# A two-layer graph network: the stage between the two edge stages is woven, tile by tile, into the second one

## The chip, the cores and the metric

The program runs on one core of a Trainium2 chip, in fp32. The metric is the device time of one execution in microseconds. The core has TensorE (PE; its weight loads are listed as PEld), VectorE (DVE), ScalarE (ACT), GpSimd (POOL) and SyncE (SP); each runs its own instructions in order, and they meet through semaphores. Transfers are issued from the queues of SP, ACT and POOL.

## What is computed

A node table `x` (6250 nodes, 64 scalars and 32 vectors of three, 160 floats) passes two message layers over the same 206250 edges (33 a node), which are sorted by `dst`. Cut to what matters here:

```python
h = relu(layernorm(x))
# layer 0: gather h[src] per edge, weight by an edge network, sum by dst
o_s = agg_s @ lin2_ws * a / sqrt(96)
o_v = einsum('nci,cd->ndi', agg_v, lin2_wv) * a / sqrt(128)
pre = (sc_s + o_s, sc_v + o_v)
x = x + concat(silu(pre_s[:, :64]), sigmoid(pre_s[:, 64:96]) * pre_v)
h = relu(layernorm(x))
# layer 1: messages from h[dst] times edge_attr_4, summed by src
msgs = tp(h[dst], edge_attr; wm000, wm011, wm101, wm110) + lin(h[dst]; lm0, lm1)
agg = segment_sum(msgs, src)
out = x_after_layer_0 + (h + tp(h, agg; wu000, wu011, wu101, wu110) + lin(h; lu0, lu1))
```

The part between the layers, from `o_s` to the products of `h` with the message weights, is the middle stage below.

## The kernel before

`build` runs its stages one after the other. Nodes come in 49 tiles of 128, edges in 404 groups of 4 x 128; four groups make an iteration, 101 in all (`EIT`).

1. `input_nodes`: layer norm and first products of all node tiles; it also sets up where edges go, and tests that the edges fit the fast path. `BAD` counts what doesn't; with `BAD > 0` the slow `general_edges` would run, which here it doesn't.
2. `messages_by_window`, the first edge stage, writes sums by node into the table T (2.5 KB a node) in DRAM.
3. `middle_nodes` (L692) takes seven batches of seven tiles. Per tile it loads a row of T (`tables`, L755), gathers its blocks into AG (ScalarE L814 to L818, VectorE L934 to L940), transposes AG on TensorE (`turn`, L876), copies the result into AT (L824), multiplies with lin2's weights (`lin2`, L883 and L885) and adds onto SC (`add_sc`, L947). Per batch it does the sigmoid (L828), gate, residual sum and layer norm, with a square root on ScalarE (L832). Then, per tile, it transposes H (`turn_h`, L893 and L894), copies it into HS and HV (L843, L844), multiplies with the message weights (`messages`, L901 and L902), copies the products into YT (ScalarE L851 and L852, VectorE L1000 and L1002) and stores X0, X1 and Y (L778).
4. `second_by_window` (L1012), the second edge stage. Per two groups (`half`, from SP's queue) it loads a window of 128 rows of Y per group (L1095), which rank nodes the edges have (L1096) and edge attributes (L1099). Per group VectorE marks 100 bins (`bins_of`, L1253), TensorE counts ranks and running totals (`ranks`, `totals`, L1197 to L1206; `hits` on VectorE, L1277, between them), ScalarE copies the attributes into a PSUM bank pA (`attributes`, L1169), VectorE forms one-hot weights (`onehots`, L1284), TensorE multiplies them with the window (`messages`, L1215, four fp32 matmuls), ScalarE copies the result (L1144), VectorE finishes the places (`places`, L1291 to L1301) and POOL scatters 4 x 128 rows into the table M (L1120). From iteration `CUT` = 51 on, each iteration also sums one node tile's part out of what the first half scattered: two loads on ScalarE's queue (`load`, L1162), two selects on VectorE (L1269), twenty matmuls (`sums`, L1238) and a copy (`taken_out`, L1149).
5. `sums_transposed` adds the second half's part and transposes; `update_nodes` (L1500) does the last tensor product: seven iterations of sixteen steps, in which `turn` and `output` of the iteration before stand in seven consecutive steps.

The order of the work on each engine is written out by hand. In the second edge stage `groups` (L1062) calls `each(now, earlier)` per group, so a group's second part is woven with the next group's first. TensorE's order is:

```python
def each(now, earlier):
    if earlier:
        totals(q, g, 0); ranks(q, g, 1); totals(q, g, 1)
    if now:
        ranks(q, g, 0)
        messages(q, i, k, g)
```

On ScalarE a group's `attributes` stand ahead of the `messages` copy of the group before. `half(i, k)` waits until the messages of that buffer's earlier groups are done.

Of the kernel before, what the change touches and what calls it, by code (L numbers as in the profile page):

```python
# [4 lines left out]
FP32 = mybir.dt.float32  # L5
# [6 lines left out]
P = 128  # L12
# [147 lines left out]
def input_nodes(nc, io, scratch, SC, X, BAD, rel, delta, attr, bucket, slot, lane):  # L160


    with ExitStack() as ctx:
# [21 lines left out]
        up = sb("w_up", [P, GROUPS])  # L185
# [7 lines left out]
        links, first_set = sem("w_links"), sem("w_first_set")  # L193
# [15 lines left out]
        def _(sp):  # L209
# [3 lines left out]
            sp.dma_start(base[:, :], io["dst_first"].to_broadcast([P, GROUPS])).then_inc(dst_in, 16)  # L213
            for a0, a1 in ((0, 96), (96, 101)):
                sp.dma_start(rdst[a0:a1, :, :], io["dst_row"].rearrange("(a b) (c e) -> a (b c) e", b=2, c=2)[a0:a1, :, :]).then_inc(dst_in, 16)
# [101 lines left out]
        def _(dve):  # L317
# [47 lines left out]
            def window(u):  # L365

                if u == 0:
                    starts = base[:, :].unsqueeze(2).to_broadcast([P, GROUPS, GT])
                    dve.wait_ge(dst_in, 64)
# [8 lines left out]
                elif u == 2:  # L378
                    dve.wait_ge(first_set, 1)
                    dve.wait_ge(delta_ready, 1)  # L380
                    nc.vector.tensor_scalar(up[:, :], delta[:, :], 0.0, None, ALU.is_ge).then_inc(links, 1)
# [310 lines left out]
def middle_nodes(nc, io, scratch, SC, RES):  # L692
# [4 lines left out]
    with ExitStack() as ctx:  # L697
# [39 lines left out]

        def run(eng, body):

            for i in range(3):  # L740
                body(i, True, i >= 1, i >= 2)
            with eng.Fori(3, NIT) as i:
                body(i, True, True, True)
            body(NIT, False, True, True)
            body(NIT + 1, False, False, True)

        @blk.sync
        def _(sp):
            def tables(i, tiles):
                for u in tiles:  # L750

                    if not (isinstance(i, int) and i == 0):
                        sp.wait_ge(combined, (i - 1) * NSUB + u + 1)
                        sp.wait_ge(copied, (i - 1) * NSUB + u + 1)
                    sp.dma_start(TT[:, u, :], t_rows[:, bass.ds(i * NSUB + u, 1), :].rearrange("p o d -> p (o d)")).then_inc(t_in[u], 16)  # L755

            tables(0, range(2))
            sp.dma_start(a[:, :], io["node_lane"]).then_inc(a_in, 16)
            sp.dma_start(l2s[:, :], io["lin2_ws"]).then_inc(w_in, 16)
            sp.dma_start(l2v[:, :], io["lin2_wv"]).then_inc(w_in, 16)  # L760
            sp.dma_start(ws[:, 0:64], io["wm000"]).then_inc(w_in, 16)
            sp.dma_start(ws[:, 64:128], io["lm0"]).then_inc(w_in, 16)
            sp.dma_start(ws[:, 128:160], io["wm011"]).then_inc(w_in, 16)
            sp.wait_ge(w_zeroed, 1)
            for k in range(3):
                r = slice(V * k, V * k + V)
                sp.dma_start(wv[r, V * k:V * k + V], io["wm101"]).then_inc(w_in, 16)
                sp.dma_start(wv[r, 96 + V * k:96 + V * k + V], io["lm1"]).then_inc(w_in, 16)
                sp.dma_start(wv[r, 192 + S * k:192 + S * k + S], io["wm110"]).then_inc(w_in, 16)

            def rows(i, part):
                first, end = (0, 4) if part == 0 else (4, NSUB)
                sp.wait_ge(ht_ready, i * NSUB + end)
                store_block(sp, scratch["X0"], 2, i, part, HS[:, :, :].rearrange("p t n -> p (t n)"), xt_out[part])
                store_block(sp, scratch["X1"], 3, i, part, HV[:, :, :].rearrange("p t n -> p (t n)"), xt_out[part])
                sp.wait_ge(y_act, i * NSUB + end)
                sp.wait_ge(y_dve, i * NSUB + end)
                sp.dma_start(y_rows[:, bass.ds(i * NSUB + first, end - first), :], YT[:, first:end, :]).then_inc(y_out[part], 16)  # L778

            def body(i):  # L780
                for part, tiles in ((0, range(4)), (1, range(4, NSUB))):
                    if not (isinstance(i, int) and i < 3):
                        rows(i - 3, part)
                    tables(i, tiles)

            tables(0, range(2, NSUB))
            body(1)
            body(2)
            with sp.Fori(3, NIT) as i:
                body(i)  # L790
            for i in range(NIT - 3, NIT):
                for part in range(2):
                    rows(i, part)
            for part in range(2):
                sp.wait_ge(y_out[part], 16 * NIT)
                sp.wait_ge(xt_out[part], 16 * 5 * NIT)

        @blk.gpsimd
        def _(pool):
            nc.gpsimd.memset(wv[:, :], 0.0).then_inc(w_zeroed, 1)  # L800
            identity(nc, pool, ident[:, :], id_ready)
            nc.gpsimd.memset(YT[:, :, :], 0.0).then_inc(y_zeroed, 1)
# [4 lines left out]
        @blk.scalar  # L807
        def _(act):
            def aggregates(i, u):
                k = u % 2  # L810
                t_loaded(act, i, u)

                wait_from(act, turned, before(i, u))
                nc.scalar.activation(AG[:, k, 0:S], TT[:, u, 0:S], ACT.Copy)  # L814
                for x in range(3):
                    first, step = column(1 + x, W2[0]), column(1 + x, W2[1]) - column(1 + x, W2[0])
                    nc.scalar.activation(blocks(AG[:, k, :], 96 + P * x, V, 2, V), blocks(TT[:, u, :], first, step, 2, V), ACT.Copy)
                nc.scalar.activation(blocks(AG[:, k, :], 160, 128, 3, V), blocks(TT[:, u, :], S, V, 3, V),  # L818
                                     ACT.Copy).then_inc(copied, 1)

            def transposed(i, u):
                act.wait_ge(turned, i * NSUB + u + 1)
                wait_from(act, o_done, before(i, u))
                nc.scalar.activation(AT[:, u % 2, :, :], pT[:, :, :], ACT.Copy).then_inc(at_ready, 1)  # L824

            def gates(i):
                act.wait_ge(pre_ready, (i + 1) * NSUB)
                nc.scalar.activation(gate[:, :, :], SC[:, bass.ds(i * NSUB, NSUB), 0:96], ACT.Sigmoid).then_inc(gate_ready, 1)  # L828

            def root(i):  # L830
                act.wait_ge(var_ready, i + 1)
                nc.scalar.activation(stat[:, 2, :], stat[:, 1, :], ACT.Sqrt, bias=eps[:, :],  # L832
                                     scale=1.0 / D).then_inc(std_ready, 1)

            def transposed_h(i, u):
                n, k = i * NSUB + u, u % 2
                act.wait_ge(ht_done, n + 1)

                if u in (0, 3):
                    wait_from(act, xt_out[u // 3], 16 * 5 * i)  # L840
                if u == 0:
                    wait_from(act, y_done, n)
                nc.scalar.activation(HS[:, u, :], pTH[0:S, 0, :], ACT.Copy)  # L843
                nc.scalar.activation(HV[:, u, :], pTH[0:96, 1, :], ACT.Copy).then_inc(ht_ready, 1)  # L844

            def vector_parts(i, u):
                k = u % 2
                act.wait_ge(y_done, i * NSUB + u + 1)
                if u in (0, 4):
                    wait_from(act, y_out[u // 4], 16 * i)  # L850
                nc.scalar.activation(blocks(YT[:, u, :], 3 * D + S, D, 2, 96), blocks(pYv[k][:, :], 0, 96, 2, 96), ACT.Copy)  # L851
                nc.scalar.activation(blocks(YT[:, u, :], 0, D, 3, S), blocks(pYv[k][:, :], 192, S, 3, S),  # L852
                                     ACT.Copy).then_inc(y_act, 1)

            def body(i, lin2, norm, messages):
                weave([(aggregates, i, 0, lin2), (transposed, i, 1, lin2), (transposed_h, i - 2, 1, messages),
                       (vector_parts, i - 2, 2, messages), (lambda i, u: root(i) if u == 4 else None, i - 1, 2, norm)])
                if lin2:
                    gates(i)

            act.wait_ge(eps_set, 1)
            act.wait_ge(y_zeroed, 1)
            run(act, body)

        @blk.tensor
        def _(pe):
            pe.wait_ge(id_ready, 2)
            pe.wait_ge(w_scaled, 7)

            def turn(i, u):  # L870
                n, k = i * NSUB + u, u % 2
                pe.wait_ge(copied, n + 1)
                pe.wait_ge(combined, n + 1)
                wait_from(pe, at_ready, n)
                for j, c in enumerate((0, 96, 224, 352)):
                    last = nc.tensor.transpose(pT[:, j, :], AG[:, k, c:c + P], ident[:, :])  # L876
                last.then_inc(turned, 1)
# [11 lines left out]
            def turn_h(i, u):  # L889
                if u == 0:  # L890
                    pe.wait_ge(h_ready, i + 1)
# [1207 lines left out]
```

## Time and profile before

| | us |
|---|---|
| median of three runs (7208.1, 7282.17, 7295.88) | 7282.17 |
| the profiled execution | 7301.87 |
| its span | 7300.0 |

Busy in the span: PE 4741.9 us (65%), PEld 2811.6, DVE 3692.8 (51%), POOL 3491.2 (48%), ACT 986.1 (14%). The span in 40 slices of 182.5 us begins like this; a digit is a busy share in tenths, PEclk is the granted clock of TensorE in tenths of full speed:

```
PE   6777777777777777769444444444444454477999
POOL 1555555555555554520455555555555555403554
PEclk9788888888888888865666666667777777798999
```

Slices 1 to 17 are the input and first edge stage, 18 and 19 the middle stage, 20 to 35 the second edge stage, and the rest the sums and the update. A busy time is a sum over stages with different limits. "Idle before" and the waits name what released an engine; "issue" is time in which the engine waited for nothing that the profile shows, and "remote" is a release whose source the profile cannot place on a line.

### The profile page before, as it was taken

What the parts mean: (1) busy time and instruction counts of PE and PEld (TensorE: products, weight loads), DVE (VectorE), ACT (ScalarE), POOL (GpSimd) and SP (SyncE); (2) the same over time, 40 slices, a digit from 0 to 9 for tenths busy, and PEclk for the clock granted to TensorE, in tenths of its full rate; (3) what the DMA queues carried; (4) which work ended last, traced back from release to release, by engine and by line L of the source; (5) the groups of instructions that cost most, each with busy time, mean ns of one, the idle gap of its engine ahead of it and who ended that gap; (6) DMA issues with size and microseconds to landing.
All of it is one profiled execution on the core that took longest, in us unless ns stands there. A gap on an engine that the chain in (4) does not pass through costs nothing. (4 is left out here: it accounts for less than half of the span.)

```text
span 7300.0 us, 109361 instructions
## 1 busy us (share of the span) xinstructions
PE 4741.9 (65%) x31082; PEld 2811.6 (39%) x31082; DVE 3692.8 (51%) x10254; ACT 986.1 (14%) x2620; POOL 3491.2 (48%) x3385
## 2 busy tenths in 40 slices
PE   6777777777777777769444444444444454477999
PEld 3333333333333333346333333334333344362333
DVE  6454445455444544445444444444444444446887
ACT  1000000000000000024211111111111111100000
POOL 1555555555555554520455555555555555403554
PEclk9788888888888888865666666667777777798999
DMA  5444444444444444434444444445555555597775
GB/s 180 127 126 127 128 134 128 128 130 126 127 127 132 131 127 127 127 97 136 131 122 112 120 120 117 114 125 167 167 171 165 166 171 166 178 383 225 234 240 179
DMA packets 513460, 1102.13 MB, mean 151 GB/s; under 512 B 115531, under 2 KB 297757, under 8 KB 500212
## 3 DMA queue, kind: packets, MB, share of 16 engines
q1 hardware_dynamic: 276966, 694.28, 30.4%
q0 software_dynamic: 158672, 282.68, 13.5%
q10 hardware_dynamic: 77730, 124.02, 5.2%
q8 instruction: 51, 0.84, 0.0%
q14 instruction: 41, 0.33, 0.0%
HBM read 716.03 MB, written 384.59 MB: 151 GB/s over the span
## 5 line engine op out<-in xcount | busy, mean ns | idle before, releaser
L528 POOL DMA_INDIRECT e_g<-h_table,e_src x1616 | 1531.9, 948 | 1471.7 <-DVE e_pr L103 988.7
L1120 POOL DMA_INDIRECT m_table<-e_ms,e_rows x1616 | 1590.5, 984 | 1253.0 <-issue 809.7
L103 DVE TENSOR_TENSOR e_pr<-e_pW,e_g 128x128 f32<-128x128 f32 (+1 forms) x4848 | 1051.3, 294 | 1492.7 <-remote 1354.2
L620 PE MATMUL e_pS<-e_pr,e_st 128*32 128x160 f32 x12928 | 1008.0, 342 | 665.4 <-issue 660.8
L1205 PE MATMUL e_pR<-e_bin,e_rest 128*128 128x200 bf16 x808 | 245.1, 303 | 1520.8 <-DVE e_hit L1277 1031.1
L620 PEld LDWEIGHTS e_pS<-e_pr,e_st 128*32 128x32 f32 x12928 | 513.9, 120 | 1264.7 <-issue 1228.1
L1277 DVE TENSOR_TENSOR e_hit<-e_pR,e_bin 128x200 f32<-128x200 f32 x808 | 293.3, 363 | 1241.5 <-remote 1006.5
L607 PE MATMUL e_pW<-e_fc,e_hid 128*128 128x448 f32 x1616 | 780.3, 607 | 40.5 <-issue 39.9
L1215 PE MATMUL e_pM<-e_yw,e_oh 128*128 128x160 f32 x3232 | 772.8, 402 | 7.9 <-DVE e_oh L1284 7.9
L1205 PEld LDWEIGHTS e_pR<-e_bin,e_rest 128*128 128x128 bf16 x808 | 83.9, 104 | 1697.0 <-DVE e_hit L1277 1128.9
L1215 PEld LDWEIGHTS e_pM<-e_yw,e_oh 128*128 128x128 f32 x3232 | 668.0, 266 | 14.1 <-issue 8.2
L1144 ACT ACTIVATE e_ms<-e_pM 128x640 f32<-128x640 f32 x404 | 284.0, 703 | 1757.6 <-DMA n_wv<-in_sc_wv 930.7
L607 PEld LDWEIGHTS e_pW<-e_fc,e_hid 128*128 128x128 f32 x1616 | 357.8, 228 | 414.5 <-issue 367.2
L1607 POOL TENSOR_TENSOR u_z<-u_rep,u_a 128x1344 f32<-128x1344 f32 x112 | 342.3, 3056 | 336.0 <-DVE u_z L1631 336.0
L556 ACT ACTIVATE e_w<-e_pS 128x160 f32<-128x160 f32 x404 | 123.3, 305 | 2360.8 <-DMA n_wv<-in_sc_wv 1561.0
L1284 DVE SCALAR_TENSOR_TENSOR e_oh<-e_rel,e_node,e_pA 128x512 f32<-128x512 bf16 x404 | 299.3, 741 | 128.2 <-issue 79.3
L598 PE MATMUL e_pH<-e_es,e_fc 128*128 128x512 f32 x404 | 320.9, 890 | 22.2 <-DMA e_es<-in_es 19.9
L628 PE MATMUL e_pS<-e_w,e_cy 128*128 128x160 f32 x806 | 283.4, 440 | 66.6 <-issue 59.6
L1709 PE MATMUL u_pU<-u_z,u_w 128*64 128x448 f32 x1568 | 323.4, 550 | 2.1 <-POOL u_z L1607 1.1
L1169 ACT ACTIVATE e_pA<-e_attr 128x512 f32<-128x512 f32 x404 | 241.5, 598 | 531.4 <-DMA e_attr<-in_attr_row 398.3
L1631 DVE TENSOR_TENSOR u_z<-u_rep,u_a 128x1792 f32<-128x1792 f32 x112 | 226.9, 2026 | 87.5 <-DMA u_rep<-x_table 43.2
L1253 DVE TENSOR_TENSOR e_bin<-e_bins,bucket_kept 128x400 bf16<-128x400 f32 x404 | 231.8, 574 | 69.2 <-DMA m_table<-e_zero 45.8
(192 smaller groups left out, 5588.8 us busy)
## 6 DMA issues: line engine op xcount, KB each, us to landing
m_table<-e_zero SPq DMA_DIRECT2D x100, 1610.0 KB
e_mb<-m_table ACTq DMA_DIRECT2D x98, 805.0 KB
n_mb<-m_table SPq DMA_DIRECT2D x98, 805.0 KB
u_rep<-x_table SPq DMA_DIRECT2D x112, 672.0 KB
e_attr<-in_attr_row SPq DMA_DIRECT2D x202, 320.0 KB
e_es<-in_es SPq DMA_DIRECT2D x202, 256.0 KB
e_rel<-rel_row SPq DMA_DIRECT2D x202, 256.0 KB
u_rep<-x_table SPq DMA_DIRECT2D x112, 448.0 KB
```

The costliest lines, as they stand in the source:

```text
L103: mult = lambda o, a, b: nc.vector.tensor_tensor(o, a, b, ALU.mult)
L528: nc.gpsimd.indirect_dma_start(G[:, 2 * k + g, t, :], None, scratch["H0"], bass.IndirectOffsetOnAxis(ap=src[:, k, tile:tile + 1], axis=0)) ...
L598: nc.tensor.matmul(pH[:, :], fc1[:, :], es[:, k, :], start=True, stop=True).then_inc(hid_done, 1)
L607: nc.tensor.matmul(pW[pair][:, :], hid[:, k, P * pair:P * pair + P], fc2[:, :], start=True, stop=True).then_inc(w_done, 1)
L620: last = nc.tensor.matmul(pS[g][WIN * c:WIN * c + WIN, :], ST[:, k, GT * g + t, c, :], taken(pr, c), start=(t == 0), stop=False, skip_grou ...
L1120: nc.gpsimd.indirect_dma_start(scratch["M"], bass.IndirectOffsetOnAxis(ap=rows[:, j, t:t + 1], axis=0), MS[:, j, t, :], None).then_inc(sen ...
L1205: nc.tensor.matmul(both_tiles, rest[:, :], pair(g, half), start=False, stop=True, skip_group_check=True)
L1215: last = nc.tensor.matmul(pM[g][:, t // 2, D * (t % 2):D * (t % 2) + D], OH[:, g, P * t:P * t + P], YW[:, k, g, :], start=True, stop=True)
L1277: nc.vector.tensor_tensor(HIT[:, t, :], pR[:, :, :], BIN[:, g, t, :], ALU.mult).then_inc(hit_ready, 1)
L1284: nc.vector.scalar_tensor_tensor(OH[:, g, :], rel[:, k, g, :], node[:, :], pA[g][:, :], ALU.is_equal, ALU.mult).then_inc(oh_ready, 1)
L1607: nc.gpsimd.tensor_tensor(Z1[:, n % 4, :, :], REP[:, n % RING, 0:3, :], A1[:, hb, :, :], ALU.mult).then_inc(z1_ready, 1)
L1709: nc.tensor.matmul(pU0[hb][half, :], w, z, start=(q == 0 and m < 2), stop=(q == QS - 1 and m == 6), skip_group_check=True)
```

## The change

- `middle_nodes` now has all its work under `general`, which runs it only with `BAD > 0`. The node tiles are worked in `second_by_window` instead. Iteration I has node tile I and the edge groups of iteration I - 3 (`AHEAD`); so three iterations have a tile and no groups, 46 have both, two (`MIDDLE`) end the last tiles, and the second half has none. The loop is unrolled over seven tiles.
- A tile's steps stand between the groups j = 0 to 3: transposes at the end of j = 0, lin2 and `turn_h` of the tile before at the end of j = 1, the messages matmuls at the end of j = 3, and their copies at the start of the next j = 0. The square root stands at the start of j = 0 and the sigmoid at the end of j = 2, each for one tile.
- lin2 takes the transposed row of T as it is: five transposes, five accumulating matmuls of 128 x 192, with weights folded on the host; the gather into AG goes.
- SP waits for a tile's Y store ahead of the first `half` that reads it, and issues per tile a Y store, a table load, and every third or fourth tile five stores of X0 and X1. T and Y rows have three places each, in the memory that the second half uses for its part sums.
- pA has one buffer where it had two; two PSUM banks are shared by the nodes and the part sums. The part sums are written over SC.
- `input_nodes` also tests that no edge window is ahead of the node tiles (`bound`), which counts into `BAD`.
- `update_nodes` does `turn` and `output` in every second step, and the four small matmuls with `l0` and `l1` in steps 2 to 5 of a half instead of its last.

```diff
-            body(0, 0)
-            with eng.Fori(1, CUT) as i:
+            for u in range(2 * NSUB):
+                body(u - AHEAD if u >= AHEAD else None, 0, tile=(u // NSUB, u % NSUB))
+            with eng.Fori(2, NIT) as m:
+                for u in range(NSUB):
+                    body(NSUB * m + u - AHEAD, 0, tile=(m, u))
+            for u in range(MIDDLE):
+                body(TILES + u - AHEAD, 0, tile=(NIT, u))
+            with eng.Fori(TILES + MIDDLE - AHEAD, CUT) as i:
                 body(i, 0)
...
+            def tile(m, u, i):                                 
+                there, mt, ut = back(m, u, AHEAD)
+                if there:
+                    sp.wait_ge(y_out[PLACE[ut]], 16 * nth(mt, ut))
+                    for k in range(2):
+                        half(i, k)
+                there, mt, ut = back(m, u, 2)
+                if there:
+                    messages_out(mt, ut)
+                there, mt, ut = back(m, u, -2)
+                if there:
+                    table(mt, ut)
...
-                wait_from(act, oh_ready, q - 1)
-                nc.scalar.activation(pA[g][:, :], attr[:, k, g, :], ACT.Copy).then_inc(a_done, 1)
+                wait_from(act, oh_ready, q)
+                nc.scalar.activation(pA[:, :], attr[:, k, g, :], ACT.Copy).then_inc(a_done, 1)
...
+            def nodes(m, u, j, late):
+                I = NSUB * m + u
+                if j == 0 and not late:
+                    there, mt, ut = back(m, u, 1)
+                    if there:
+                        act.wait_ge(var_ready, I)
+                        nc.scalar.activation(stat[:, 2:3], stat[:, 1:2], ACT.Sqrt, bias=eps[:, :], scale=1.0 / D).then_inc(std_ready, 1)
+                    there, mt, ut = back(m, u, 2)
+                    if there:
+                        act.wait_ge(y_done, I - 1)
...
+                        nc.scalar.activation(blocks(yt, 0, D, 3, S), blocks(p_vectors, 192, S, 3, S), ACT.Copy).then_inc(y_act, 1)
+                elif j == 0 and back(m, u, 0)[0]:
+                    act.wait_ge(turned, I + 1)
+                    nc.scalar.activation(AT[:, 0:4, :], p_first, ACT.Copy)
+                    nc.scalar.activation(AT[:, 4, :], p_last, ACT.Copy).then_inc(at_ready, 1)
+                elif j == 1 and late:
...
+                        act.wait_ge(ht_done, I)
...
+                        nc.scalar.activation(HV[:, ut, :], p_turned[0:96, 1, :], ACT.Copy).then_inc(ht_ready, 1)
+                elif j == 2 and late and back(m, u, 0)[0]:
+                    act.wait_ge(pre_ready, I + 1)
+                    nc.scalar.activation(gate[:, :], SC[:, bass.ds(I, 1), 0:96].rearrange("p o d -> p (o d)"), ACT.Sigmoid).then_inc(gate_ready, 1)
...
+            def nodes(m, u, j, late):
+                I = NSUB * m + u
+                if not late:
+                    return
+                if j == 0 and back(m, u, 0)[0]:
+                    pe.wait_ge(t_in[PLACE[u]], 16 * nth(m, u))
...
+                    for c in range(5):
+                        last = nc.tensor.transpose(p_first[:, c, :] if c < 4 else p_last, TT[:, PLACE[u], P * c:P * c + P], ident[:, :])
+                    last.then_inc(turned, 1)
+                elif j == 1:
+                    if back(m, u, 0)[0]:
+                        pe.wait_ge(at_ready, I + 1)
+                        for c in range(5):
+                            last = nc.tensor.matmul(p_lin, AT[:, c, :], w2[:, c, :], start=(c == 0), stop=(c == 4), skip_group_check=True)
+                        last.then_inc(o_done, 1)
+                    if back(m, u, 1)[0]:
+                        pe.wait_ge(h_ready, I)
+                        nc.tensor.transpose(p_turned[0:96, 1, :], H[:, S:D], ident[:, :])
+                        nc.tensor.transpose(p_turned[0:S, 0, :], H[:, 0:S], ident[:, :]).then_inc(ht_done, 1)
+                elif j == 3 and back(m, u, 1)[0]:
+                    _, mt, ut = back(m, u, 1)
+                    pe.wait_ge(ht_ready, I)
...
+                    nc.tensor.matmul(p_scalars, HS[:, ut, :], ws[:, :], start=True, stop=True, skip_group_check=True).then_inc(y_done, 1)
...
+                elif j == 2 and not late and now:
+                    dve.wait_ge(o_done, I + 1)
+                    nc.vector.scalar_tensor_tensor(row(SC, I), p_lin, a[:, bass.ds(I, 1)], row(SC, I), ALU.mult, ALU.add).then_inc(pre_ready, 1)
+                elif j == 3 and now:
...
+                    if not late:
+                        dve.wait_ge(gate_ready, I + 1)
...
```

## Rows read from the trace of the kernel before

**Rows 1.** Timeline at stage borders: start us, us, engine, line, operation, [idle before].

```profile
3199.15 1.00 SPq L755 DMA_DIRECT2D n_t<-t_table  x2
...
3496.18 0.39 SPq L778 DMA_DIRECT2D y_table<-n_y  x1
...
3503.08 1.80 POOL L1124 MEMSET e_attr<- 128x2048 f32 x1 [298.20 <-POOLq L118]
...
3515.09 2.47 PE L1215 MATMUL e_pM<-e_yw,e_oh 128*128 128x160 f32 x8 [7.92 <-DVE e_oh L1284]
```

**Rows 2.** Busy us by window: PE, PEld, DVE, ACT, POOL PEclk, DMA share, GB/s.

```profile
3200.00:3500.00 300.00, 256.63 (x882) 190.94 (x882) 146.95 (x493) 133.30 (x519) 4.88 (x2) 0.52 0.40 135
4000.00:4200.00 200.00, 92.15 (x480) 77.44 (x480) 91.49 (x240) 39.77 (x90) 115.17 (x119) 0.66 0.43 119
5200.00:5400.00 200.00, 94.87 (x728) 78.42 (x728) 93.07 (x238) 39.01 (x91) 110.55 (x111) 0.77 0.57 167
6800.00:7200.00 400.00, 400.00 (x2239) 127.18 (x2238) 347.13 (x235) 8.83 (x18) 210.91 (x69) 1.00 0.74 236
```

**Rows 3.** Rank reduces (L1291) of both halves: count, duration ns, first and last start.

```profile
L1291 DVE TENSOR_REDUCE e_rank_of<-e_hit x202: 570/570/571, 3518.5 to 4882.1; 128x4 f32<-128x400 f32 x101
...
L1291 DVE TENSOR_REDUCE e_rank_of<-e_hit x187: 570/570/571, 4985.7 to 6327.3; 128x4 f32<-128x400 f32 x187
```

**Rows 4.** Timeline of one cycle, first half: start us, us, engine, line, operation.

```profile
4060.84 0.57 DVE L1291 TENSOR_REDUCE e_rank_of<-e_hit 128x4 f32<-128x400 f32 x1
...
4061.34 2.47 PE L1215 MATMUL e_pM<-e_yw,e_oh 128*128 128x160 f32 x8
...
4061.94 0.96 POOL L1120 DMA_INDIRECT m_table<-e_ms,e_rows  x1 [2.06 <-issue]
...
4064.74 0.57 DVE L1291 TENSOR_REDUCE e_rank_of<-e_hit 128x4 f32<-128x400 f32 x1
...
4065.22 1.32 PE L1215 MATMUL e_pM<-e_yw,e_oh 128*128 128x160 f32 x8
...
4074.60 0.96 POOL L1120 DMA_INDIRECT m_table<-e_ms,e_rows  x1 [0.30 <-issue]
...
4077.86 0.37 DVE L1277 TENSOR_TENSOR e_hit<-e_pR,e_bin 128x200 f32<-128x200 f32 x1 [7.43 <-remote]
```

**Rows 5.** Timeline of two rank reduces in the second half.

```profile
5243.20 0.57 DVE L1291 TENSOR_REDUCE e_rank_of<-e_hit 128x4 f32<-128x400 f32 x1
...
5246.35 0.57 DVE L1291 TENSOR_REDUCE e_rank_of<-e_hit 128x4 f32<-128x400 f32 x1
```

**Rows 6.** Waits, first half (3515 to 4875): us in total, times, longest.

```profile
DVE e_hit L1277 <- remote: 451.7, 132, 7.4
```

**Rows 7.** POOL's scatters, same stretch: busy us, mean ns, idle before.

```profile
L1120 POOL DMA_INDIRECT m_table<-e_ms,e_rows x798 | 771.7, 967 | 598.3 <-issue 391.3 <-DVE e_rows L1301 206.3 <-ACT e_ms L1145 0.6
```

**Rows 8.** Middle stage by line, 49 tiles: count, busy us, mean ns, idle.

```profile
L876 PE MATMUL n_pT<-n_ident,n_ag 128*128 128x128 f32 x196 | 52.4, 422 | 52.1 <-DVE n_ag L940 32.0 <-ACT n_ag L818 19.2 <-issue 1.0
...
L901 PE MATMUL n_pYs<-n_ws,n_hs 64*128 64x160 f32 x98 | 43.0, 539 | 0.0
...
L902 PE MATMUL n_pYv<-n_wv,n_hv 96*128 96x384 f32 x98 | 78.5, 903 | 0.0
...
L824 ACT ACTIVATE n_at<-n_pT 128x512 f32<-128x512 f32 x49 | 29.1, 593 | 20.9 <-PE n_pT L876 20.4
```

**Rows 9.** Timeline of ScalarE at a table load in the middle stage.

```profile
3319.06 0.33 ACT L852 ACTIVATE n_y<-n_pYv 128x192 f32<-128x192 f32 x1
3319.40 1.28 ACT L832 ACT_TABLE_LOAD   x1
3320.70 0.30 ACT L832 ACTIVATE n_stat<-n_stat,n_eps 128x7 f32<-128x7 f32 x1
```

**Rows 10.** DMA issues in the middle stage: count and KB each.

```profile
n_t<-t_table SPq DMA_DIRECT2D x28, 320.0 KB
...
y_table<-n_y SPq DMA_DIRECT2D x5, 1600.0 KB
```

More of the change, by code:

```diff
@@ L736, in middle_nodes, with general @@
         blk = ctx.enter_context(nc.Block())
+        def general(eng, run):
+            with eng.If(eng.value_load(BAD[0:1, 0:1], min_val=0, max_val=EPAD + P * GROUPS) > 0):
+                run()
         def run(eng, body):
@@ L748, in _ @@
         def _(sp):
[L749 to L758, printed above, removed]
@@ L792, in _ @@
                 for part in range(2):
[L793 to L796, printed above, removed]
+                    sp.wait_ge(y_out[part], 16 * NIT)
+                    sp.wait_ge(xt_out[part], 16 * 5 * NIT)
+            general(sp, all_tiles)
         @blk.gpsimd
         def _(pool):
-            nc.gpsimd.memset(wv[:, :], 0.0).then_inc(w_zeroed, 1)
-            identity(nc, pool, ident[:, :], id_ready)
@@ L821, in transposed @@
[L821 to L833, printed above, removed]
@@ L865, in _ @@
+            general(act, all_tiles)
         @blk.tensor
         def _(pe):
[L867 to L877, printed above, removed]
@@ L879, in lin2 @@
-            def lin2(i, u):
-                k = u % 2
-                pe.wait_ge(at_ready, i * NSUB + u + 1)
-                wait_from(pe, pre_ready, before(i, u))
-                nc.tensor.matmul(pO[k][:, 0:96], AT[0:96, k, 0, :], l2s[:, :], start=True, stop=True)
-                for j in range(3):
-                    last = nc.tensor.matmul(pO[k][:, 96 + V * j:128 + V * j], AT[:, k, 1 + j, :], l2v[:, :],
-                                            start=True, stop=True)
-                last.then_inc(o_done, 1)
@@ L1015, in second_by_window, with nth @@
+            general(dve, all_tiles)
+MIDDLE = 2
+AHEAD = 3
+PLACE = (0, 1, 0, 1, 0, 1, 2)
+def nth(m, u):
+    return 3 * m + u // 2 + 1 if u < NSUB - 1 else m + 1
+def second_by_window(nc, io, scratch, BAD, bucket, slot, lane, SC, RES, PART):
     with ExitStack() as ctx:
@@ L1107, in run @@
                 sp.wait_ge(attr_zeroed, 1)
-                iterate(sp, EIT, lambda i: [half(i, k) for k in range(2)])
+                for u in range(NSUB):
+                    tile(0, u, u - AHEAD if u >= AHEAD else None)
+                with sp.Fori(1, NIT - 1) as m:
+                    for u in range(NSUB):
+                        tile(m, u, NSUB * m + u - AHEAD)
+                for u in range(NSUB + MIDDLE):
+                    tile(NIT - 1 + u // NSUB, u % NSUB, TILES - NSUB + u - AHEAD)
+                for k, times in enumerate((3, 3, 1)):
+                    sp.wait_ge(y_out[k], 16 * times * NIT)
+                with sp.Fori(TILES + MIDDLE - AHEAD, EIT) as i:
+                    for k in range(2):
+                        half(i, k)
+                for part in range(2):
+                    sp.wait_ge(xt_out[part], 16 * 5 * NIT)
             fast(sp, run)
@@ new lines, in run @@
+            def run():
+                act.dma_start(w2[:, :, :].rearrange("p c d -> p (c d)"), io["lin2"]).then_inc(w_in, 16)
+                act.dma_start(w2s[:, :], io["lin2_scale"]).then_inc(w_in, 16)
+                act.dma_start(a[:, :], io["node_lane"]).then_inc(w_in, 16)
+                act.dma_start(ws[:, :], io["message_ws"]).then_inc(w_in, 16)
+                act.dma_start(wv[:, :], io["message_wv"]).then_inc(w_in, 16)
+                act.wait_ge(eps_set, 1)
+                act.wait_ge(y_zeroed, 1)
+                groups(act, each, part, load, nodes)
```

609 lines of the change are left out of this document (406 added, 203 removed).

## The prediction

> **What bounds the kernel now.** I read the borders of the stages in the timeline first, then the busy time by stage, the pace of the second edge stage, one of its cycles, and its waits. One profiled execution took 7301.9 us; the sum below is made against it. The median of the runs shown is 7282.2, 20 us less, which I take off at the end.
>
> The stages run one after the other. The middle stage begins at 3199.15 with its first table load; the second edge stage's first instruction stands at 3503.08, its first message matmul at 3515.09 [rows 1]. So the middle takes 303.9 us, with no scatter under it and TensorE busy 257 of 300 us at a granted clock of 0.52, near the lower of its levels, 1.2 GHz [rows 2].
>
> In the second edge stage no engine is full: in 200 us of its first half TensorE is busy 92, VectorE 91, ScalarE 40 and POOL 115 us [rows 2]. One rank reduce (L1291) marks a group. The first half's 201 intervals from 3518.5 to 4882.1 give 6.78 us a group, 27.1 an iteration of four groups; the second half's 186 give 7.21 and 28.9 [rows 3]. POOL spends 771.7 us on 798 scatters there, 0.97 each [rows 7]; with 0.30 between them sixteen take 20.2 us, so POOL is idle 7 us of 27.
>
> What fills the 27 us shows in one cycle [rows 4]. Two groups follow each other in 3.90 us (reduces at 4060.84 and 4064.74). Then the hit product of the next group waits 7.43 us for something "remote", a completion of TensorE, up to 4077.86, while POOL issues eleven scatters without a break, the first at 4061.94, the last ending at 4075.6. So the loop of the engines (ranks, hits, totals, one-hots, messages) is short and is held up behind a burst. The wait rows have 451.7 us of this over the first half, 9.0 an iteration [rows 6]. Without the hold a group takes 3.15 us when the clock is up [rows 5] and 3.9 when it is down; I take 3.7, so 14.8 an iteration.
>
> **The change, part by part.** The middle stage goes: -303.9. A shell of it stays (a register test and barriers on each engine); between its last store issue at 3496.18 and the next stage's first instruction lie 6.9 us [rows 1], and I keep 4 for it. That makes -300.
>
> Three iterations with node work and no groups stand ahead (AHEAD is 3). Tile 0 needs its table row, transposes, lin2, gate, norm, turn, messages and its Y store before the first half-load of edges may start, as SP now waits for that store. Three chains of about 11 us (the exposures below without the waits of the groups), some 6 for the store to land and, as now, 8 from the load's issue to the first message, make about 47 us from the stage's start to the first message, where it is 12.0 now: +35, between +25 and +50.
>
> Forty-seven iterations grow by some x. Work added per tile on TensorE, from the middle's rows [rows 8]: five transposes where four take 52.4/49 = 1.07 us, so 1.3; lin2 as five matmuls of 192 columns (four of 160 take 1.32 us at the higher clock and 2.47 at the lower [rows 4], so 2.0 to 3.7), 2.8; two transposes of H, 0.8; messages (43.0 + 78.5)/49 = 2.5 at the lower clock, 2.2 mixed. These 7.1 us stand in program order between the groups and delay what is behind them: totals, ranks and messages, for which VectorE and ScalarE wait. Between the steps stand copies that the next step or the next group's attributes wait for: the transposed table 0.59 and 0.3 [rows 8], HS and HV 0.6, sqrt with its table load 1.28 + 0.30 and two Y copies 0.66 [rows 9], gate and norm about 1.1 in view, and eight hand-offs between engines at 0.2 (the last two are estimates; 0.1 more on each hand-off is 0.8). Together 13.5. The engines' loop is 14.8 + 13.5 = 28.3 us, and POOL's 20.2 lie under it.
>
> What comes late next are completions behind scatters. At 7 us a group, the four scatters of a group (5 us) no longer join into bursts of eight and more, and in the cycle shown the second group still ran while the burst was 3 us old (reduce at 4064.74, burst from 4061.94). So of today's 9.0 I leave 0.7 a group, 2.7. That gives 31.0: x = 3.9. Below, the nearest row is the second half, which carries a tile's part sums in each iteration (twenty matmuls, two loads, two selects) and is 1.7 us slower than the first [rows 3]; no row excludes that x is 0, as the second half has the clock at 0.77 against 0.66 [rows 2]. Above, all of the 9.0 stays: 37.3, x = 10.2. I take 3.9, nearer to the lower row, because the groups spread out.
>
> SP's queue: a table row of 320 KB and a Y store of 400 KB (1600 for four tiles) per iteration [rows 10] come ahead of a half-load, and five X stores after every third or fourth tile. The store's wait, for a tile's Y copies, ends at an iteration's beginning; the half-load behind it is due when two groups are through, so I count nothing. Uncovered, 720 KB at the middle's mean of 135 GB/s [rows 2] are 5.3 us an iteration, inside the range.
>
> pA becomes one buffer: a group's attribute copy waits for the one-hots before it. The two take some 1.3 us (an estimate: both are 512 columns wide, like the 0.59 copy [rows 8]) in a loop of 3.7, so nothing; uncovered, 0.59 over the second half's 200 groups, 118 us. Part sums in SC, the extra test in the input stage and five weight loads on ScalarE's queue cost under 2 us.
>
> Sqrt and sigmoid now alternate per tile: two table loads where there were two per seven tiles. One takes 1.28 us; the copy before it ends at 3319.39 and the root starts at 3320.70 [rows 9]. One is in the 13.5; sigmoid's is hidden where ScalarE waits for lin2's sum, and costs 60 us over 47 tiles where it doesn't. The Trainium skill (ScalarE: Activation LUTs, What ACT_TABLE_LOAD costs) adds a drain of about 1.38 us to every switch, which speaks against the change; by it the sum would be 2 x 1.38 x 47 = 130 us higher, an estimate from that page. The trace does not agree: no such gap stands on either side of the load.
>
> Update: turns, outputs and four small matmuls move to other steps. TensorE is busy 400 of 400 us there at clock 1.00 and VectorE 347 [rows 2]; TensorE's work stays the same: 0, within 10 either way.
>
> **Sum.** -300 + 35 + 47 x 3.9 (183) = -82: 7301.9 - 82 = 7220, and less 20 for the median, 7200.
>
> **Rivals.** Each is -265 + 47x, less 20. The first: node work hides as the part sums do, x = 1.7, -185, 7097. For it: POOL and the other engines have idle time, and the nearest stage did just this. Against it: part sums have one step on TensorE and one hand-off back per iteration, a node tile has four of each, and groups queue behind them.
>
> The second ends on the other side: completions stay held behind scatters for today's 9.0 us an iteration, on top of the longer loop: 37.3 us, x = 10.2, +214, 7496. It is slower by over 2% from x = 8.8 (35.9 us an iteration) on. For it: the hold is in every cycle now, and four more completions per tile can be caught. Against it: it takes long bursts, and those need a loop quicker than POOL.
>
> The third: the edge windows outrun the node tiles, the new test sets BAD, and the general path runs, far slower than before. A group has 512 edges at 33 per node, 15.5 nodes, so an iteration moves on by 62 nodes while the tiles move by 128: next to excluded.
>
> **How the numbers follow.** About 2% (146 us) is what a measurement of this kernel can tell from no change: x under 2.5 (29.6 us) is faster, x over 8.8 slower. The forecast, with x from 2.5 to 8.8, has 0.42; the first rival, with all smaller x, 0.36; the second 0.20; the third 0.02. So faster 0.36, same 0.42, slower 0.22. The range goes from x = 0.7 (7050) to x = 9.9 (7480), and leaves out some of the first and half of the second and third rival.
>
> **What would show it.** In the profile after: reduces 7.7 to 7.8 us apart in the iterations with a tile and 7.2 in the second half; the first message 47 us after the stage's start; "remote" waits at the hit product well under 9 us an iteration, with POOL's bursts at four scatters; table loads of 1.28 us without a gap; update as long as before. Bursts of eight and more with waits of 7 us would show the second rival, reduces under 7.4 us apart the first. What would make it wrong altogether is TensorE's clock: at the lower level alone the loop is 4 x 3.9 + 15.5 = 31 us before any hold, at the higher about 25.

## The result, and the profile after

| | before | after |
|---|---|---|
| median of ten runs each, us | 7282.4 | 7115.9 |
| profiled execution, us | 7301.9 | 7114.9 |
| span, us | 7300.0 | 7113.1 |

The ratio is 0.9774, with a 95% interval from 0.9746 to 0.9802: 2.3% faster. It is clearly faster than before, but the interval reaches across the border of 2% that the prediction drew. The prediction had 7200 and a range from 7050 to 7480.

The timeline at the stage borders, to be read against [rows 1]: the first edge stage's last store issue, the second edge stage's first instruction, its first message matmul.

```profile
3191.92 3.96 ACTq L567 DMA_DIRECT2D t_table<-e_w  x2
3211.09 0.39 ACTq L1336 DMA_DIRECT2D e_w<-in_lin  x1
...
3254.92 2.47 PE L1380 MATMUL e_pM<-e_yw,e_oh 128*128 128x160 f32 x8 [1.77 <-DVE e_oh L1483]
```

The middle stage is gone, and 43.8 us (12.0 before) pass between the second edge stage's first instruction and its first message.

The rank reduces of the iterations with a tile, then those of the second half; the form is that of [rows 3].

```profile
L1490 DVE TENSOR_REDUCE e_rank_of<-e_hit x185: 570/570/571, 3260.6 to 4562.2; 128x4 f32<-128x400 f32 x185
...
L1490 DVE TENSOR_REDUCE e_rank_of<-e_hit x193: 570/570/571, 4744.9 to 6140.6; 128x4 f32<-128x400 f32 x193
```

184 intervals in 1301.6 us are 7.07 us a group, 28.3 an iteration; before it was 27.1. The second half has 192 in 1395.7, 7.27 and 29.1, hardly more than the 28.9 of before.

Busy time by window, for [rows 2]: the first twelve iterations with a tile, the later ones, the second half, the update.

```profile
3260.00:3600.00 340.00, 196.50 (x959) 165.94 (x959) 170.01 (x525) 108.30 (x247) 179.82 (x180) 0.70 0.48 132
3600.00:4560.00 960.00, 542.77 (x2939) 456.00 (x2940) 527.85 (x1636) 341.42 (x764) 542.57 (x553) 0.77 0.52 144
4740.00:6130.00 1390.00, 662.13 (x4949) 546.09 (x4948) 639.98 (x1631) 270.62 (x624) 765.76 (x765) 0.76 0.57 166
6600.00:7000.00 400.00, 400.00 (x2164) 125.73 (x2162) 334.25 (x228) 8.82 (x18) 201.95 (x66) 1.00 0.71 226
```

TensorE's granted clock is up where node work was added: 0.70 and 0.77 in the first two windows, against 0.66 [rows 2]; over the whole of these iterations it is 0.75, over the first half before 0.68. In the update TensorE is as full as before (400 of 400 us), but goes through 2164 instructions where it went through 2239: each iteration takes 97.1 us, where it took 93.8 (the starts of its first matmul of a step, 80 steps apart, over five).

The waits for something "remote" in the iterations with a tile (3260 to 4562), for [rows 6]:

```profile
ACT e_at L1320 <- remote: 109.3, 11, 11.2
...
DVE e_shared L1527 <- remote: 73.2, 20, 7.1
ACT e_shared L1316 <- remote: 66.3, 20, 6.7
DVE e_hit L1476 <- remote: 65.0, 23, 5.1
```

At the hit product 65.0 us are left, 1.4 an iteration where it was 9.0. The others are completions of the node tile's own matmuls (its transposes; its message products, for which two engines wait at once). POOL's unbroken runs of scatters were 66 times eight long, 26 times four and 8 times twelve in the first half before; with a tile they are four in 84 cases, eight in 34 and twelve in 7 (counted from POOL's instructions with under 0.6 us between). In the second half, which has no tiles, "remote" waits at the hit product still come to 505.5 us.

The difference of the two profiled executions, 187 us, adds up from the traces: the first edge stage ends 5.5 later; from its last store's end to the first message 265.7 less (59.0 against 324.7); to the first reduce 2.2 more; the first half 51.0 more (1435.3 against 1384.3); the second half 5.6 more; from the last reduce to the update's first step 7.2 less; the update and end 21.5 more.

### The profile page after: what moved, and what is told of

Same layout as the page of the kernel before. It is cut to its first block and busy times, and to the rows that moved or that the text cites. A ratio compares the mean times of both kernels' runs of the same rounds, so it can differ in the third digit from the quotient of the medians.

```text
span 7113.1 us, 108835 instructions
## 1 busy us (share of the span) xinstructions
PE 4722.2 (66%) x31229; PEld 2811.4 (40%) x31229; DVE 3698.8 (52%) x10504; ACT 1080.9 (15%) x2593; POOL 3503.9 (49%) x3384
## 3 DMA queue, kind: packets, MB, share of 16 engines
q0 software_dynamic: 158672, 282.68, 13.9%
## 5 line engine op out<-in xcount | busy, mean ns | idle before, releaser
L1380 PEld LDWEIGHTS e_pM<-e_yw,e_oh 128*128 128x128 f32 x3232 | 650.1, 260 | 7.4 <-issue 2.2
L670 DVE TENSOR_TENSOR e_st<-e_pK,attr_kept 128x1024 f32<-128x1024 f32 x202 | 247.4, 1225 | 31.9 <-remote 4.1
```

Of the source, the lines that this page charges most:

```text
L1380: last = nc.tensor.matmul(pM[g][:, t // 2, D * (t % 2):D * (t % 2) + D], OH[:, g, P * t:P * t + P], YW[:, k, g, :], start=True, stop=True)
```

## The experiments

Ratios are against the kernel before on the same chip, so they are compared with 0.9774. Paces come from the starts of the rank reduces in each trace, as above; "an iteration" without more is one with a tile.

### The update as before

```diff
-                        if n % 2 and n > 1 and not (isinstance(i, int) and i == 0):
-                            output(i - 1, (n - 3) // 2)
+                        if 3 <= n < 3 + NSUB and not (isinstance(i, int) and i == 0):
+                            output(i - 1, n - 3)
...
-                if q in (3, 4, 5):
...
+                if q == QS - 1:
...
+                    for c in quarter:
...
```

> The changed kernel with update_nodes as it was before, all else as changed. In the traces the update takes 97.1 us an iteration after the change and 93.7 before. Theory A (the three l1 matmuls stand in three steps now and no longer overlap: 39.2 us where 13.3 were): the 20 us come back, 7116 - 20 = 7096, 93.7 us an iteration. Rival B (turns and outputs in every second step cost it): the same 20 us here, told apart by the next run. Rival C (the update is as long as before and something ahead of it, such as later transfers, costs it): 7116, 97 us an iteration.

Measured: 0.9739 (0.9704 to 0.9774), 94.0 us an update iteration. The interval overlaps the changed kernel's own, so the update's pace in the trace is what decides. Rival C falls: the loss is in the update itself.

### The three l1 matmuls in one step

```diff
-                if q in (3, 4, 5):
-                    r = slice(V * quarter[q - 3], V * quarter[q - 3] + V)
-                    nc.tensor.matmul(pU1[r, :], l1[r, :], NV[r, hb, :], start=False, stop=False, skip_group_check=True)
+                if q == 3:
+                    for c in quarter:
+                        r = slice(V * c, V * c + V)
+                        nc.tensor.matmul(pU1[r, :], l1[r, :], NV[r, hb, :], start=False, stop=False, skip_group_check=True)
```

> The changed kernel with its three l1 matmuls together in step 3 of a half instead of in steps 3, 4 and 5; turns and outputs stay spread. Theory A: the l1 matmuls take about 13 us again, the update 93.7 us an iteration, 7096 in all. Rival B (the spread turns cost it): no gain, 97 us an iteration, 7116.

Measured: 0.9719 (0.9683 to 0.9755), 93.6 us an update iteration. Theory A holds and B falls: turns and outputs are still spread here. TensorE's timeline has the l1 matmuls of one step, first in the changed kernel (three such rows in each half of an iteration):

```profile
6728.51 0.93 PE L1990 MATMUL u_pU<-u_nv,u_l 32*32 32x448 f32 x2
...
6734.98 0.93 PE L1990 MATMUL u_pU<-u_nv,u_l 32*32 32x448 f32 x2
...
6741.58 0.93 PE L1990 MATMUL u_pU<-u_nv,u_l 32*32 32x448 f32 x2
```

and in this run:

```profile
6732.81 0.95 PE L1991 MATMUL u_pU<-u_nv,u_l 32*32 32x448 f32 x6
```

Six instructions side by side take 0.95 us, and two alone take 0.93: each uses 32 rows and 32 columns of the array (the 32*32 of the rows), and those of one step overlap. Over the stage it is 39.2 us against 13.3, as it was before; the rows are those of the kernel before, the changed kernel and this run:

```profile
L1740 PE MATMUL u_pU<-u_nv,u_l 32*32 32x448 f32 x84 | 13.3, 546 | 0.0
...
L1990 PE MATMUL u_pU<-u_nv,u_l 32*32 32x448 f32 x84 | 39.2, 546 | 0.0
...
L1991 PE MATMUL u_pU<-u_nv,u_l 32*32 32x448 f32 x84 | 13.3, 546 | 0.0
```

### One buffer for pA, in the kernel before

```diff
-        pA = [ctx.enter_context(nc.psum_tensor(f"e2_pA{k}", [P, GT * P], FP32)) for k in range(2)]
+        pA = ctx.enter_context(nc.psum_tensor("e2_pA", [P, GT * P], FP32))
...
-                wait_from(act, oh_ready, q - 1)
+                wait_from(act, oh_ready, q)
...
```

> The kernel before with one PSUM buffer pA instead of two, nothing else. Forecast of the prediction: no cost, 7282, 27.1 us an iteration in the first half and 28.9 in the second. Rival: the attribute copy comes into the loop, 0.3 to 0.6 us a group over 404 groups, 7400 to 7520.

Measured: 0.9995 (0.9965 to 1.0025), 27.0 us an iteration in the first half and 28.4 in the second. It costs nothing that can be told.

### One scatter of four, before and after

Both kernels with this edit, and the waits for scatters counting one instead of four. They leave three quarters of the messages out of the sums, and each was timed in one execution, so their paces are read and not their times:

```diff
-                for t in range(GT):
+                for t in range(1):
                     nc.gpsimd.indirect_dma_start(
```

> The kernel before with one scatter of four per group in the second edge stage (three quarters of the messages are left out of the sums); everything ahead of the scatters is as before. Theory H (an iteration's 27.1 us are 14.8 us of engine loop and some 12 of completions held behind bursts): without bursts of eight the hold goes, 15 to 18 us an iteration, no 'remote' wait at the hit product. Rival L (the loads of the halves or the engines' own waits set the 27): 24 to 27 us.

> The changed kernel with one scatter of four per group (three quarters of the messages are left out of the sums). The prediction's terms, 14.8 + 13.5 of the node tile's work in line, give 28.3 us an iteration even without scatters. Reading M (the trace after shows gaps between rank reduces that put the node's work in line at about 10): 24 to 25 us. Reading N (the node's work hides in the holds, and there is little of it in line): under 21 us.

The rank reduces of the first half, kernel before:

```profile
L1291 DVE TENSOR_REDUCE e_rank_of<-e_hit x205: 569/570/571, 3498.8 to 4367.2; 128x4 f32<-128x400 f32 x103
```

and of the iterations with a tile, changed kernel:

```profile
L1490 DVE TENSOR_REDUCE e_rank_of<-e_hit x186: 570/570/571, 3245.7 to 4288.9; 128x4 f32<-128x400 f32 x186
```

These are 4.26 us a group, 17.0 an iteration, and 5.64, 22.6. In neither is there a "remote" wait left, that is a hold: a wait for a completion that comes late behind scatters. So theory H holds: of the 27.1 us before, 10.1 went with the scatters. But the 17.0 are not the engines' loop alone. In the run of the kernel before, ScalarE's attribute copy still waits for a load of attributes, and VectorE's one-hots wait for that copy (waits from 3500 to 4370):

```profile
ACT e_pA L1169 <- DMA e_attr<-in_attr_row: 296.4, 64, 6.7
...
DVE e_oh L1284 <- ACT e_pA L1169: 158.2, 50, 4.7
```

The second row is 3.1 us an iteration, so the loop alone is about 13.9 (an estimate: 17.0 - 3.1). In the changed kernel's run no wait for such a load is left in the iterations with a tile. So the node tile makes an iteration without holds longer by 22.6 - 17.0 = 5.6 us, and its own work in line, the part that other work does not cover, is at most about 22.6 - 13.9 = 8.7: the difference fills the wait for the load. Neither is 13.5; reading M's 24 to 25 was too high as well, and reading N's 21 too low.

With scatters the holds are 28.3 - 22.6 = 5.7 after and 10.1 before: of the 5.6 us that the tile adds, 4.4 are paid by shorter holds. Fewer scatters also relieve the transfers, and TensorE's granted clock was higher in these runs (0.80 and 0.82, against 0.68 and 0.75 with all scatters), so 10.1 and 5.7 are what scatters cost in all: holds, traffic and clock.

The second halves of both take 22.5, 5.5 more than 17.0, where with scatters the second half was 1.8 slower than the first. That is mostly no work in line: from 4500 to 5480, in the run of the kernel before, the one-hots wait 327.7 us for attribute copies, 7.5 an iteration, and the copies 490.3 us for their loads.

### Without the sigmoid

```diff
-rearrange("p o d -> p (o d)"), ACT.Sigmoid).then_inc(gate_ready, 1)
+rearrange("p o d -> p (o d)"), ACT.Copy).then_inc(gate_ready, 1)
```

> The changed kernel with a copy in place of the sigmoid of the gates, so that ScalarE stays with sqrt's table and loads none per tile (the gates are left out of the computation). In the trace after, sqrt's load stands in a wait, sigmoid's 1.28 us right ahead of the next group's attributes. Account by these rows: 49 x 1.28 = 63 us less, 7050 on the chip of the changed kernel's first runs. By both loads in line: 125 us less. By the page's drain on top of both, 260 less. Rival H (the time is in the holds, POOL takes it up): under 20 us less.

Measured: 0.9784 (0.9719 to 0.9849, from two executions), 28.2 us an iteration against 28.3. The gates are left out of this computation. No table is loaded per tile any more and next to nothing is gained: the interval lies above 0.969, which the 63 us of the first account would make, and the pace allows 0.1 us an iteration. In the changed kernel ScalarE's timeline shows where the two loads stand:

```profile
3820.44 0.20 ACT L1268 ACTIVATE e_ms<-lane_kept 128x4 f32 x1
3820.66 1.28 ACT L1333 ACT_TABLE_LOAD   x1
3821.96 0.28 ACT L1333 ACTIVATE e_gate<-sc_kept 128x96 f32 x1
...
3823.48 1.28 ACT L1310 ACT_TABLE_LOAD   x1
3827.84 0.29 ACT L1310 ACTIVATE e_stat<-e_stat,e_eps 128x1 f32<-128x1 f32 x1 [3.07 <-issue]
```

Sqrt's lies in a wait of ScalarE. Sigmoid's is followed at once by its function, and what it delays is caught up where the loop is held anyway; that last part is argued from the run's equal time, not seen in a row.

### Two waits on POOL

```diff
+                def nodes(m, u, j, late):
+                    I = NSUB * m + u
+                    if late or (isinstance(m, int) and I < AHEAD):
+                        return
+                    if j == 2 and back(m, u, 1)[0]:
+                        pool.wait_ge(y_done, I)
+                    if j == 3 and u < NSUB - 1 and back(m, u, -1)[0]:
+                        pool.wait_ge(turned, I + 2)
...
```

This came from one hold of the changed kernel's first iterations. POOL's first and last scatter of twelve, TensorE's last transpose, and the copy that needs it:

```profile
3420.86 1.29 POOL L1241 DMA_INDIRECT m_table<-e_ms,e_rows  x1 [2.23 <-DVE e_rows L1500]
...
3430.97 0.42 PE L1419 MATMUL e_pZ<-e_ident,e_shared 128*128 128x128 f32 x1
...
3435.27 0.96 POOL L1241 DMA_INDIRECT m_table<-e_ms,e_rows  x1 [0.30 <-issue]
...
3438.58 0.60 ACT L1320 ACTIVATE e_at<-e_pX 128x512 f32<-128x512 f32 x1 [11.16 <-remote]
```

The transposes end at 3431.39, the burst at 3436.23, and the copy starts at 3438.58: 7.2 us after its data, 2.3 after the burst.

> The changed kernel with two waits added on POOL, nothing taken away: ahead of the third group's scatters in an iteration for the message products of the node tile, ahead of the fourth's for the transposes of the next tile. Theory H (what costs in the iterations with a tile are TensorE completions held behind bursts of scatters, and POOL is idle 8 of 28 us): the copies that wait for these two completions come 2 to 5 us earlier, an iteration takes 25 to 27 us instead of 28.3, the first twelve lose their 30, 6990 to 7060 in all. Rival S (POOL's own time decides; each wait is added to it): 1.5 to 3 us more an iteration, 7180 to 7260.

Measured: 0.9725 (0.9689 to 0.9761), 27.7 us an iteration. The interval overlaps the changed kernel's; the pace is below that of the four profiled kernels without these waits and with all scatters and tiles (28.1 to 28.3: the changed kernel, the update as before, l1 in one step, no sigmoid). The first twelve take 27.2 where they took 30.1; the later ones stay as they were (27.9 and 27.7). The holds moved on: HS's copy, which had no such row, now waits 140.8 us "remote", 16 times. H's direction holds, its size only for the first twelve.

### Three waits, and two waits with l1 in one step

The first adds a wait for `ht_done` ahead of an iteration's first group; both are built on the kernel with l1 in one step (0.9719).

> The kernel with l1 in one step and three waits on POOL per tile: the two of the earlier run and one ahead of the first group's scatters for the transposes of H. In the run with two waits the copies of HS and HV waited 141 us 'remote', as the delayed scatters of two groups joined. Theory H: that goes, and as the engines' loop without scatters is 22.6 us, an iteration falls from 27.7 to 26 or 27, ratio 0.965 to 0.970. Rival S (a third wait on POOL only delays its scatters): 28 to 29.5 us, ratio 0.974 to 0.982.

> The kernel with l1 in one step and the two waits on POOL of the earlier run. If the two gains (the update's 20 us; 24 us from waits on POOL) stand side by side: ratio 0.9774 - 0.0028 - 0.0033 = about 0.970, update 93.6 us an iteration and 27.7 in the iterations with a tile. If they don't: 0.972 to 0.973, as each alone.

Measured: three waits 0.9726 (0.9692 to 0.976), 28.6 us an iteration; two waits 0.9683 (0.9651 to 0.9714), 27.7, with 93.6 us an update iteration. With the third wait POOL itself waits 342 us for the node tile's TensorE steps (126 of it for the new one): by the pace it is rival S there. The paces of the two gains stand side by side, and the interval lies below the changed kernel's; it overlaps that of l1 in one step alone, so the time by itself does not show what the two waits add. It is the fastest kernel of the study that computes everything, 7026.8 us median where the kernel before takes 7246.6 on that chip.

### Bursts of four by force

Both runs are built on the kernel with l1 in one step (0.9719). POOL waits, ahead of a group's scatters, until three (then two) of the group before have landed; so that this can be told, the landings of a group count in two semaphores instead of one:

```diff
+                if not (isinstance(q, int) and q == 0):
+                    wait_from(pool, sent[(j - 1) % RING], 16 * EARLY * ((i if j else i - 1) + 1))
...
```

> The kernel with l1 in one step, and POOL waiting ahead of each group's scatters until the first three of the group before have landed; nothing taken away. Theory H (bursts over four scatters hold the completions): bursts become four with a gap of 1 to 2 us, 24 to 27 us an iteration in both halves instead of 28 to 29, 6800 to 6950. Rival S (POOL's path is added to): 29 to 31 us, 7150 to 7300.

> As the run with drained bursts, but POOL waits only until the first two scatters of the group before have landed. There the bursts were four with a gap of 2.3 us and an iteration 28.4 and 30.8. With about 1.1 us of gap: if completions come free in it (theory H), 4 x (5.06 + 1.1) = 24.6 us an iteration, both halves, 6750 to 6900; if they come only when nearly all has landed (theory D: what holds them is the queue of scatters not yet landed, not POOL's unbroken issue), 27 to 29 us, no gain on 0.972.

Measured: with three landed 0.9901 (0.9871 to 0.993), 28.4 us an iteration and 30.8 in the second half; with two 0.9766 (0.9726 to 0.9806), 29.1 and 28.5. With three, 174 of 188 bursts are of four, with a mean gap of 2.34 us. The "remote" waits nearly go: all of them together are 70 us in the iterations with a tile, where the changed kernel has 314, and 17 in the second half, where it has 506. What is left at the hit product, and what ScalarE's message copy waits for instead:

```profile
L1483 DVE TENSOR_TENSOR e_hit<-e_pR,e_bin 128x200 f32<-128x200 f32 x368 | 132.8, 361 | 26.8 <-remote 12.8 <-PE e_pR L1371 8.6 <-issue 0.2
...
L1273 ACT ACTIVATE e_ms<-e_pM 128x640 f32<-128x640 f32 x183 | 128.6, 703 | 434.4 <-DMA m_table<-e_ms,e_rows 419.3 <-issue 9.9 <-PE e_pM L1387 4.9
```

A burst of four takes 4.80 us, and 4 x (4.80 + 2.34) = 28.6, about the 28.4 measured: POOL's path, with its wait for landings, now sets the pace, and the message copy waits 419.3 us until the scatters of four groups ago have landed. So theory H is right on the holds and wrong on the time, which is rival S's (7194 us median, in its 7150 to 7300). With two landed the bursts join again (30 of eight, 18 of twelve) and the holds are back, 314 us at the table copy. Neither gains. That long runs of scatters go with the holds is shown; what in the queue of scatters holds the completions is not.

## Why the prediction was right or wrong

The result lies in the range and just outside the forecast case: faster by 2.3%, which was given 0.36, where "within 2%" had 0.42; the interval covers both. The forecast was 84 us too high.

**The middle and the three iterations ahead.** -300 and +35 were forecast, -265 together; the traces give -265.7 from the end of the last store of the first edge stage to the first message. The two parts are off by little, in opposite directions: the shell took 6.4 us instead of 4 (15.2 from the last store's end to the next instruction, 8.8 before), and the first message comes 43.8 us after the first instruction, not 47.

**What 47 iterations cost.** Here the forecast failed, by its largest term: x = 3.9, 183 us, where the traces show 1.2 (28.3 less 27.1) and 51 us for the first half. Of the working's three numbers one was about right: the group loop without hold was put at 14.8, from the quickest neighbours in the trace, and is some 13.9 (17.0 with the wait for loads, of which the prediction had nothing). The tile's work in line was put at 13.5, by adding up its TensorE steps, copies and hand-offs as if each stood in the way; it is 8.7 at most, and 5.6 beside the wait for loads. This is the step that failed. And the hold left after the change was put at 2.7; it is 5.7. Against the forecast's 14.8 + 13.5 + 2.7 = 31.0 stand 13.9 + 8.7 + 5.7 = 28.3: the hold that was too small took back much of the tile that was too large, which is luck. The sum 28.3 of the first two terms happened to equal the measured iteration, but without holds it is 22.6.

**The mechanism.** That holds behind scatters are what fills an iteration, and shrink when the groups spread out, was right: 10.1 to 5.7 us. That they would go because each burst is of four was half right: 41 of 138 bursts are still of eight or twelve, and in the run that forces four they do nearly go. The term that was mis-sized is the addition of the tile's steps into one chain: 8.7 us at most for 13.5. That the rest runs while the groups' own steps wait for another engine is argued; only the wait for loads, 3.1 us, is seen in a row.

**The rivals.** The first, node work hides as the part sums do (x = 1.7, 7097), was the nearest, and its sign came: reduces 7.07 us apart, under its 7.4. But the likeness is in the size alone. With one scatter of four both kinds of iteration take about 22.5 us, those with part sums mostly by waiting for loads, those with a tile without any such wait. The evidence given against it, four TensorE steps against one, did not decide. The second, today's whole hold on a longer loop, fell by its time, although its bursts of eight and waits of 7 us are still there. The third did not come: the general path did not run.

**SP's queue, pA, table loads.** All were put at nothing or inside the 13.5, and pA and the table loads were run alone: 0.9995, and 28.2 against 28.3 us. SP's queue was not tried by itself; in the iterations with a tile neither the changed kernel nor its one-scatter run has a wait for the loads of edges or of the table among its rows. The Trainium skill's drain of about 1.38 us at a table switch (ScalarE: Activation LUTs, What ACT_TABLE_LOAD costs) shows in no row after the change either: the load at 3820.66 begins 0.02 us after the end of the copy, and its function starts 0.02 after the end of the load.

**Update: 0, within 10.** Wrong: +21.5 us from the update's first step to the end. The step that failed reads "TensorE's work stays the same". The count of instructions stays, their overlap doesn't, and the row of the update before told of it (84 l1 instructions of 546 ns each would be 45.9 us one after the other, and were busy for 13.3).

**The clock**, which the last sentence of the prediction feared, moved with the added work from 0.68 to 0.75, to the good side. What that gave in time was not tried by itself.

## What to carry to other kernels

Where a loop's time is mostly holds by another agent, work put into it can be paid from the holds first, as most of it was here. Measure the loop with that agent cut down (here one scatter of four) before adding up exposures, and look at what still waits in that run, here for loads, before calling the rest the loop. Before moving small matmuls that use a part of the array, compare their summed durations with their busy time: what overlapped with its neighbours cost three times as much here when it was spread. And a wait added on an engine with idle time can be a gain, if it lets a completion through that its burst would hold: here two waits took some 0.4 to 0.6 us off an iteration, and a third gave it back.

## What the runs showed of the hardware

A completion of TensorE that falls into a run of scatters on POOL can reach the other engines late. In the changed kernel's iterations with a tile, all 11 held table copies start 1.6 to 2.4 us after a run's end, 5.1 to 8.6 after the last transpose (2.3 and 7.2 in the cycle shown), and 22 of 23 held hit products start after a run's end too. It is not always the end of the run that counts: of 20 held message products 18 are let through while POOL still issues, 2.6 to 5.0 us after their last matmul, and of the 132 held hit products before the change 65 are. In the runs with added waits the transposes of H are held as well. With a quarter of the scatters no such wait is left in either kernel, and with runs cut to four few are.

The Trainium skill (SBUF — State Buffer, Who interferes with whom) says that TensorE never waits on anyone at SBUF's ports; the trace doesn't contradict that, as in the cycle shown TensorE goes on with the next rank matmul at 3431.19, before the transposes' modelled end, and only their completion comes late. What path delays it is open: the two runs that thinned the queue did not tell it apart.
